# The first attention stage of an eight-stage transformer kernel: split weight load, one first norm, scores by pairs of row groups, and each tile's output taken into the next tile's attention

## What was changed

The first weights (query, key, state input, column constants) get a load of their own ahead of the rest. The first norm and the norm of its result are made from one set of moments: the stage before writes both, the first into y and the norm of the norm (with a scale of 1 + EPS and EPS squared under the root) into nb. Query copies number 4 in place of 16, each with one head of each group of 32 rows; a unit's score products contract over 32 rows, and the products of two neighbouring units, in different row groups, alternate. The stream of TensorE goes by pairs m of units: scores of 2m and 2m+1, transposes of 2m-3 and 2m-2, values of the pair m-3; four banks hold scores, and the copies of transposed probabilities have six buffers in place of two. For tile t, the output projection, gated sum and second norm are in the streams at units of tile t+1 and t+2; tile 3's stay behind the loop. The tables of Exp and Gelu are called early, and the gated sum is written as gate * attention + ((1 - gate) * ssm + y). The feed-forward part goes chunk by chunk, and its bias is the first product in the bank.

```diff
...
-    "l0attn": (("cols", 16), ("headmask", 16), ("wq", D), ("bw", 64), ("wk", D), ("wv", D), ("wg", D),
+    "l0first": (("cols", 16), ("quarter", 4), ("wq", D), ("bw", 64), ("wk", D)),
+    "l0attn": (("wv", D), ("wg", D),
                ("rows", 4 * D), ("mask", 2 * 2 * 2 * P), ("cw", D), ("wo", D), ("w1", 4 * P), ("w2", 4 * D)),
...
-WEIGHTS = ATTN_AT + max(width(n) for n in ("l0attn", "l1attn", "l2attn", "l3ffn"))
...
-LOADS = ([("l0attn", None), ("l0ffn", None), ("l0ffn_qkv_0", None), ("l0ffn_rest_0", None), ("l0ffn_rest_1", None),
+PLACE["l0first"] = ATTN_AT + width("l0attn")
+WEIGHTS = ATTN_AT + max(width("l0attn") + width("l0first"), *(width(n) for n in ("l1attn", "l2attn", "l3ffn")))
+
+
+LOADS = ([("l0first", None), ("l0attn", None), ("l0ffn", None), ("l0ffn_qkv_0", None), ("l0ffn_rest_0", None), ("l0ffn_rest_1", None),
...
+        if not add:
+            nc.scalar.activation(C.ve1[:, :], C.mv[:, :, 1], ACT.Sqrt,
+                                 bias=C.eps[:, 0:1]).then_inc(*A("in", "deviation_once"))
...
-            src, dst = (C.y, C.nb) if k == "out" else (C.x, C.y)
+            src, dst = (C.y, C.nb) if k == "out" else (C.x, C.y if add else C.nb)
...
+        if not add:
+            eng.wait_ge(*A.at("in", "deviation_once"))
+            nc.vector.reciprocal(C.rs1[:, :], C.ve1[:, :]).then_inc(*V("in", "rstd_once"))
+            eng.wait_ge(*V.last())
+            for t in range(NT):
+                nc.vector.tensor_scalar(C.y[:, t, :], C.x[:, t, :], C.mv[:, t, 0:1], C.rs1[:, t:t + 1],
+                                        ALU.subtract, ALU.mult).then_inc(*V("once", t))
...
-    hT, h2T, qm = S.sb("hT", [P, T]), S.sb("h2T", [P, T]), S.sb("qm", [P, H, T])
+    hT, h2T, qm = S.sb("hT", [P, T]), S.sb("h2T", [P, T]), S.sb("qm", [P, 4, T])
...
-    pr, pT = S.sb("pr", [P, 4, 2, 2 * P]), S.sb("pT", [P, 2, 4, P])
+    pr, pT = S.sb("pr", [P, 4, 2, 2 * P]), S.sb("pT", [P, 6, 4, P])
...
-    UP_BANKS = (3, 4, 5, 7)
-    loaded = C.loaded["l0attn"], 16
+    UP_BANKS = (0, 1, 2, 5)
+    SCORES = (0, 1, 2, 5)
+    TILE, OUT = 6, 7
+    first, loaded = (C.loaded["l0first"], 16), (C.loaded["l0attn"], 16)
+    rows_of = lambda g: slice(32 * g, 32 * g + 32)
+
+    def unit(k):
+        t, m, x = k // 8, k % 8 // 2, k % 2
+        g, u = 2 * (m % 2) + x, m // 2
+        return t, g, u
...
-        pool_norm(nc, C, S, "norm_1")
...
+            if k == 6:
+                eng.wait_ge(*A.at("ssm"))
+                eng.wait_ge(*V.at("gate"))
+                nc.gpsimd.tensor_tensor(other[:, :, :], other[:, :, :], ssm[:, :, :], ALU.mult).then_inc(*G("other", 0))
+            if k == 7:
+                eng.wait_ge(*G.at("other", 0))
+                eng.wait_ge(*y_there)
+                nc.gpsimd.tensor_tensor(other[:, :, :], other[:, :, :], C.y[:, :, :], ALU.add).then_inc(*G("other", 1))
+            if k % 8 == 7 and k > 8:
+                root(k // 8 - 1)
+        root(NT - 1)
...
-        for h in range(H // 2, H):
-            eng.wait_ge(*V.at("qT"))
-            nc.scalar.activation(qm[:, h, :], qT[:, :], ACT.Copy, scale=headmask[:, h:h + 1]).then_inc(*A("qm", h))
...
+        nc.scalar.activation(early[:, :], C.ones[:, 0:1], ACT.Exp).then_inc(*A("early"))
...
+            if k % 8 == 5 and k > 8:
+                out_of_heads(k // 8 - 1)
+            if k % 8 == 3 and k > 16:
+                affine(k // 8 - 2)
+        affine(NT - 2)
+        out_of_heads(NT - 1)
+        nc.scalar.activation(early[:, :], C.ones[:, 0:1], ACT.Gelu).then_inc(*A("early_gelu"))
+        affine(NT - 1)
...
-        dve_norm(nc, C, S, C.y, C.nb, "norm_1")
-
-        eng.wait_ge(*PE.at("Q"))
-        nc.vector.tensor_scalar(qT[:, :], C.bank(6), cols[:, BQ:BQ + 1], None, ALU.add).then_inc(*V("qT"))
-        eng.wait_ge(*V.last())
-        for h in range(H // 2):
-            nc.vector.tensor_scalar(qm[:, h, :], qT[:, :], headmask[:, h:h + 1], None, ALU.mult).then_inc(*V("qm", h))
-
...
-        nc.vector.tensor_tensor_scan(sT[0:N, :], cols[0:N, DEC:DEC + 1].to_broadcast([N, T]), C.bank(5, N),
-                                     0.0, ALU.mult, ALU.add).then_inc(*V("sT"))
-        eng.wait_ge(*A.at("tanh"))
-        nc.vector.tensor_scalar(gate[:, :, :], gate[:, :, :], 0.5, 0.5, ALU.mult, ALU.add).then_inc(*V("gate"))
+        eng.wait_ge(*first)
+        for h in range(4):
+            if h == 0:
+                eng.wait_ge(*PE.at("Q"))
+            nc.vector.tensor_scalar(qm[:, h, :], C.bank(6), cols[:, BQ:BQ + 1], quarter[:, h:h + 1], ALU.add,
+                                    ALU.mult).then_inc(*V("qm", h))
...
+        def residual(t):
+            of = lambda x: x[:, t, :]
+            eng.wait_ge(*PE.at("attn", t))
+            if t == 0:
+                eng.wait_ge(*G.at("other", 1))
+            nc.vector.tensor_tensor(of(gated), ps[:, TILE, t * P:(t + 1) * P], of(gate), ALU.mult).then_inc(*V("gated", t))
+            eng.wait_ge(*V.at("gated", t))
+            nc.vector.tensor_tensor(of(x1), of(gated), of(other), ALU.add).then_inc(*V("x1", t))
+            eng.wait_ge(*V.at("x1", t))
+            nc.vector.bn_stats(C.st[:, t, :], of(x1)).then_inc(*V("stats", t))
+            eng.wait_ge(*V.at("stats", t))
+            nc.vector.bn_aggr(C.mv[:, t, :], C.st[:, t, :]).then_inc(*V("moments", t))
+            eng.wait_ge(*V.at("moments", t))
+            nc.vector.tensor_scalar(ve[:, t:t + 1], C.mv[:, t, 1:2], EPS, None, ALU.add).then_inc(*V("var", t))
+
+        def normed(t):
+            eng.wait_ge(*G.at("rstd", t))
+            nc.vector.tensor_scalar(C.nb[:, t, :], x1[:, t, :], C.mv[:, t, 0:1], rs[:, t:t + 1],
+                                    ALU.subtract, ALU.mult).then_inc(*V("nb", t))
...
+            if k % 8 == 7 and 8 < k < K:
+                residual(k // 8 - 1)
+            if k % 8 == 1 and k > 16:
+                normed(k // 8 - 2)
+        residual(NT - 1)
+        normed(NT - 1)
...
-        eng.wait_ge(*loaded)
-        eng.wait_ge(*V.at("norm_1", NT - 1))
+        eng.wait_ge(*first)
+        eng.wait_ge(*start)
         pe_turn(nc, C, S, C.nb, 5, "hT")
         eng.wait_ge(*A.at("hT"))
         nc.tensor.matmul(C.bank(6), wq, hT[:, :], start=True, stop=True).then_inc(*PE("Q"))
+        nc.tensor.matmul(C.bank(7), wk, hT[:, :], start=True, stop=True).then_inc(*PE("K"))
         nc.tensor.matmul(C.bank(5, N), bw, hT[:, :], start=True, stop=True).then_inc(*PE("u"))
+        eng.wait_ge(*loaded)
 
         def project_rows(bank, wt, b, name):
             for t in range(NT):
@@ -581,27 +649,25 @@
                 product = nc.tensor.matmul(o, C.ident[:, :], rows[:, b, :], start=False, stop=True)
             product.then_inc(*PE(name))
...
-        def scores(k):
-
-            t, h = k // (H // 2), k % (H // 2)
-            if t == 0:
-                eng.wait_ge(*V.at("qm", h))
-                eng.wait_ge(*A.at("qm", h + H // 2))
-            if k >= 3:
-                eng.wait_ge(*A.at("exp", k - 3, 1))
-            b = k % 3
-            nc.tensor.matmul(C.bank(b), C.ident_bf[:, :], mask_bf[:, int(t > 0), :, :], start=True, stop=False)
+        def scores(m):
+
+            for k in (2 * m, 2 * m + 1):
+                if k == 3:
+                    eng.wait_ge(*V.at("sT"))
+                if k >= 4:
+                    eng.wait_ge(*A.at("exp", k - 4, 1))
+                nc.tensor.matmul(C.bank(SCORES[k % 4]), C.ident_bf[:, :], mask_bf[:, int(k >= 8), :, :],
+                                 start=True, stop=False)
             for j in range(2):
-                product = nc.tensor.matmul(ps[:, b, j * 2 * P:(j + 1) * 2 * P],
-                                           qm[:, h + j * H // 2, t * P:(t + 1) * P],
-                                           kT[:, t * P:(t + 2) * P], start=False, stop=(j == 1))
-            product.then_inc(*PE("S", k))
+                for k in (2 * m, 2 * m + 1):
+                    t, g, u = unit(k)
+                    if t == 0:
+                        eng.wait_ge(*V.at("qm", 2 * u + j))
+                    product = nc.tensor.matmul(ps[:, SCORES[k % 4], j * 2 * P:(j + 1) * 2 * P],
+                                               qm[rows_of(g), 2 * u + j, t * P:(t + 1) * P],
+                                               kT[rows_of(g), t * P:(t + 2) * P], start=False, stop=(j == 1))
+                    if j:
+                        product.then_inc(*PE("S", k))
...
-        def values(k):
-            t, h = k // (H // 2), k % (H // 2)
-            eng.wait_ge(*V.at("pT", k))
-            if k == 0:
+        def values(m):
+            eng.wait_ge(*V.at("pT", 2 * m + 1))
+            if m == 0:
 
                 eng.wait_ge(*A.at("tanh"))
+            elif m % 4 == 0:
+                eng.wait_ge(*A.at("aoT", m // 4 - 1))
             for s in range(2):
                 for j in range(2):
-                    g, c = h // 4 + 2 * j, h % 4
-                    product = nc.tensor.matmul(ps[32 * g:32 * g + 32, 7, t * P:(t + 1) * P],
```

(130 more changed lines are left out.)

33 lines of the change are left out of this document (16 added, 17 removed).

## The program it belongs to

```python
x = x + _layernorm(_L0_attn_ref(_layernorm(x), ...), axis=-1)

def _L0_attn_ref(x, ...):        # H=16 heads of 8, WIN=128, N=64
    h = _layernorm(x, ln1_g, ln1_b)
    q = heads(h @ WQ + bQ); k = heads(h @ WK + bK); v = heads(h @ WV + bV)
    scores = jnp.einsum('bhqd,bhkd->bhqk', q, k) / jnp.sqrt(jnp.float32(DH))
    allowed = (diff >= 0) & (diff < WIN)
    attn = jax.nn.softmax(jnp.where(allowed, scores, -jnp.inf), axis=-1)
    ao = jnp.einsum('bhqk,bhkd->bhqd', attn, v) ...
    attn_out = ao @ WO + bO
    # s = A * s + u_t over the rows, u = h @ Bw
    ssm_out = states @ Cw
    g = jax.nn.sigmoid(h @ Wg + bg)
    x1 = x + g * attn_out + (1.0 - g) * ssm_out
    h2 = _layernorm(x1, ln2_g, ln2_b)
    return x1 + jax.nn.gelu(h2 @ W1 + b1, approximate=False) @ W2 + b2
```

## Baseline

| stretch of the profiled core | PE busy | DVE | ACT | POOL | granted PE clock |
|---|---|---|---|---|---|
| 0 to 10 us (load, first norm) | 5.71 us | 2.52 | 1.78 | 4.61 | 1.00 |
| 10 to 20 us (second norm, turn, projections) | 3.51 | 3.40 | 0.78 | 2.03 | 0.72 |
| 20 to 30 us (projections, first scores) | 10.00 | 4.96 | 5.50 | 0.00 | 0.94 |
| 30 to 40 us (the loop begins) | 5.22 | 5.33 | 6.58 | 3.12 | 0.83 |
| 60 to 90 us (the loop) | 30.00 | 20.65 | 14.29 | 14.59 | 1.00 |
| 100 to 110 us (last values, gated sum) | 5.66 | 5.37 | 0.97 | 1.55 | 1.00 |
| 110 to 120 us (second norm, feed-forward) | 5.79 | 2.08 | 3.44 | 1.01 | 0.50 |

### Profiler output for the unedited kernel

One profiled execution on the slowest core, in us unless ns is written; L12 is line 12 of the kernel. 1 busy time (PEld: TensorE's weight loads), 2 busy tenths in 40 slices (PEclk: granted clock), 3 DMA queues, 4 the chain that ended last, 5 costly groups with the idle time before them and its releaser, 6 DMA issues. The chain is left out here.

```text
span 1154.9 us, 20975 instructions; the slowest of 8 cores (1147.7 to 1154.9 us)
## 1 busy us (share of the span) xinstructions
PE 933.1 (81%) x8289; PEld 713.6 (62%) x8289; DVE 822.5 (71%) x1690; ACT 648.2 (56%) x1371; POOL 473.1 (41%) x353
## 2 busy tenths in 40 slices
PE   6897668999999999999998799488868858768643
PEld 4675447687777768777776553367756646536532
DVE  3665377888888888888886453668734786698866
ACT  2542348988978898888877335267754412121131
POOL 2343144665656747737653000335311525384000
PEclk8999779999999999999998968789989988878975
DMA  7000110020020020110000310200004000000000
GB/s 237 2 1 1 42 57 1 2 95 2 2 95 2 26 72 2 58 39 1 2 2 2 111 46 1 71 2 1 2 1 160 1 1 20 1 0 1 1 1 9
DMA packets 4609, 33.85 MB, mean 29 GB/s; under 512 B 416, under 2 KB 1440, under 8 KB 2080
## 3 DMA queue, kind: packets, MB, share of 16 engines
q1 hardware_dynamic: 4512, 32.51, 8.5%
HBM read 32.25 MB, written 0.26 MB: 28 GB/s over the span
## 5 line engine op out<-in xcount | busy, mean ns | idle before, releaser
L1315 PE MATMUL ps<-l0ffn_wqkv_upper,l0ffn_hT 128*96 128x512 f32 (+1 forms) x384 | 134.4, 432 | 23.2 <-ACT l0ffn_pr L911 14.8
L815 POOL TENSOR_TENSOR l0ffn_rq<-l0ffn_rq,l0ffn_r 128x1024 f32<-128x1024 f32 x48 | 115.3, 2402 | 61.3 <-DVE l0ffn_r L1118 61.3
L911 ACT ACTIVATE l0ffn_pr<-ps,l0ffn_negmax,l0ffn_rn 128x96 f32<-128x96 f32 x384 | 126.7, 470 | 14.2 <-DVE l0ffn_negmax L1134 13.7
L828 POOL TENSOR_TENSOR l0ffn_pr<-l0ffn_pr,l0ffn_rec 128x768 f32<-128x768 f32 x48 | 70.6, 1472 | 135.8 <-DVE l0ffn_rec L1143 135.8
L1315 PEld LDWEIGHTS ps<-l0ffn_wqkv_upper,l0ffn_hT 128*96 128x96 f32 (+1 forms) x384 | 61.4, 182 | 45.5 <-ACT l0ffn_pr L911 25.2
L1315 PE MATMUL ps<-l0ffn_wqkv_lower,l0ffn_hT 128*128 128x512 f32 (+1 forms) x192 | 77.3, 403 | 0.0
L1114 DVE TENSOR_TENSOR l0ffn_rq<-ps,l0ffn_tables_scaled 128x1024 f32<-128x1024 f32 x48 | 58.6, 1222 | 21.1 <-ACT l0ffn_squares L890 18.5
L1149 DVE COPY l0ffn_va<-ps 96x512 f32<-96x512 f32 x96 | 63.1, 676 | 10.7 <-PE ps L1315 10.2
L1375 PE MATMUL ps<-ident,l0ffn_pr 128*96 128x128 f32 x384 | 52.5, 281 | 18.8 <-ACT l0ffn_aoT L925 18.8
L957 ACT ACT_TABLE_LOAD x48 | 61.6, 1283 | 0.9
L1100 DVE TENSOR_REDUCE l0ffn_n_or_least<-l0ffn_squares 128x16 f32<-128x1024 f32 x48 | 58.1, 1211 | 4.9 <-ACT l0ffn_squares L890 4.9
(11 more groups left out here) (470 smaller groups left out, 2545.6 us busy)
## 6 DMA issues: line engine op xcount, KB each, us to landing
weights<-in_l0ffn_qkv SPq DMA_DIRECT2D x6, 1600.0 KB, 6.8
weights<-in_l0ffn_rest SPq DMA_DIRECT2D x6, 1049.0 KB, 5.2
weights<-in_l2ffn SPq DMA_DIRECT2D x1, 2288.0 KB, 9.2
weights<-in_l3attn SPq DMA_DIRECT2D x1, 2209.0 KB, 15.9
weights<-in_l2attn SPq DMA_DIRECT2D x1, 1990.0 KB, 8.8
weights<-in_l0attn SPq DMA_DIRECT2D x1, 1712.0 KB, 9.9
weights<-in_l1ffn_qkv SPq DMA_DIRECT2D x2, 832.0 KB, 9.9
weights<-in_l1ffn_rest SPq DMA_DIRECT2D x2, 793.0 KB, 11.6
```

The source lines that it names most:

```text
L815: nc.gpsimd.tensor_tensor(rq[:, u], rq[:, u], r2[:, u % 2], ALU.add).then_inc(*G(i, "rot", u))
L828: nc.gpsimd.tensor_tensor(pr[:, n % 4], pr[:, n % 4], rec[:, n % 4, :].unsqueeze(2).to_broadcast([P, 8, NK]), ALU.mult).then_inc(*G(i, "pr ...
L911: nc.scalar.activation(pr[:, n % 4, h, :], score(n)[:, h // 4, h % 4, :], ACT.Exp, bias=nm[:, n, h:h + 1], scale=over_query(n)[:, h // 4, ...
L1315: product = nc.tensor.matmul(out, hT[:, part, at:at + n], w[:, col:col + 512], start=(k == 0), stop=(k == 2))
```

## Measured

Faster: a run takes 3.0% less time than it did.

The changed kernel takes 1132.28 us (median of 4 runs, 1128.49 to 1136.53) beside 1169.88 us for the kernel before (4 runs, 1167.8 to 1170.83): a ratio of 0.9702, 95% interval 0.9648 to 0.9755, or 29 to 41 us less. The profiled execution has a span of 1126.7 us on its slowest core (8 cores: 1115.1 to 1126.7).

What follows compares the result with a forecast made beforehand. The first stage, 127 us, was taken to pass its whole saving to the kernel, with TensorE gapless in its loop. Head 16.5, loop 9 and tail 7 make 32 us: 1169.6 - 32 = 1137.5, predicted 1138 us, range 1130 to 1148.

Steps and rivals of the forecast that it cites:

- The head: Stage start up to unit 4's scores: small load and one norm start the turn earlier; scores at 21.5 against 38.0 us.
- The copies on ScalarE: In the head: ScalarE's query copies, 5.00 us, go, as does the wait of unit 3's scores for value copies and gate.
- The loop: Units after unit 4: TensorE without gaps, 2.19 us a unit before, 1.85 after, over 26 units: 9 us less.
- the pace: Loop time a unit: TensorE would need 1.75 us, VectorE 1.6 plus about 1.8 a tile; 1.85 was taken.
- a factor of two: Loop scores: two alternating row groups overlap, so scores fall from 0.86 to 0.43 us a unit.
- The tail: After the loop: one tile's output, sum and norm in place of four, and feed-forward by chunks; together 7 us less.
- the shorter chain: Tail, from the aoT copy to the feed-forward: about 6 us in place of 11.4.
- the drain of the last pair: Tail: the last pair of units drains about 2 us later, counted against the saving.
- The way to the other side: Loop: pairs make TensorE idle at half clock, 3.1 us a unit, 28 units lose 25 us: 1172 us; slower, chance 0.02.

## Looking back

### Why the prediction was right in its sum, and where its terms were off

**The main cause of the measured outcome.** The first stage ends 31.2 us earlier (mean of 8 cores, 127.0 to 95.8 us), and the rest of the kernel is unchanged within 0.4 us. Half of that is the head: the scores of unit 4 start 15.6 us earlier on core 0, because the first products no longer wait for a second norm that itself waits for the large weight load, because TensorE so keeps its full clock, and because ScalarE's query copies no longer stand in front of the exponentials. With the two norms in a row and the wait for the large load put back, the stage lost 8.5 us, the largest single part; with the scores contracting over all 128 rows it lost 7.2 us; with 8 copies put back on ScalarE ahead of the exponentials 5.9 us; with the tiles' output, sum and second norm behind the loop 4.1 us. These make 25.7 of the 31.2 us. They are not clean parts: 0.4 of the 8.5, 1.7 of the 7.2 and 1.1 of the 5.9 us are eight first feed-forward products at a lower clock (up to 5.40 us in place of 3.70), behind waits that are those of the changed kernel, and the parts need not add up, as the next point shows. The other 5.5 us, up to 8.7 without these, were not tried apart; the feed-forward's new order is in them: from its first product to y are 9.5 us with the tiles behind the loop and 11.0 us before, and 0.6 of these 1.5 us are the first products' clock (5.56 and 6.15 us), which leaves 0.9 us for bias first and chunk by chunk.

**The head, foreseen at 16.5 us, measured 15.6.** Its mechanism was right: the turn (the transpose of the normed rows, TensorE's first real work) was to start when TensorE leaves the filler products that keep it busy, at 10.2 us; it started at 10.66, straight behind them. What the prediction left out is how the two causes hang together. Splitting the load is worth 1.5 us where there is one norm, one norm is worth 0.9 us where the load is split, both together 8.5 us. About 2.3 us of that is TensorE's clock: after 5.52 us without work the query product took 2.07 us, at full clock 1.12. The Trainium skill, "TensorE: Matmul & The Clock Gate", Part 1, says that activity releases the throttle and idle time brings it back to 1.2 of 2.4 GHz. For waits of this length the traces agree, with a granted clock of 0.56 in that stretch beside 1.00 and durations nearly double; short waits went both ways, as the tail below shows.

**The copies on ScalarE, foreseen as leaving the path.** Shown, with a turn: 5 us of such copies put back moved the first exponential by 3.4 us only, and yet the stage's end by 5.9 us, since TensorE waited 2.90 us and ran its next products at half clock, and since on five of the eight cores the tail's first products lost their clock as well, which is 1.1 of the 5.9 us.

**The loop, foreseen at 9 us, measured 4.9 (unit 4 to unit 30, core 0).** This is the term that was mis-sized, by 4 us, in two places.

First, the pace, 1.3 us of the 4: a unit with the tiles' work takes 1.90 us, not 1.85. The overlap of two row groups was put at a factor of two, 0.43 us of scores a unit. It was 0.53: eight instructions take 1.06 us where full rows take 1.73, so a factor of 1.6. The factor of two had been read from line 1365 of a later stage, whose products are quarters of the array, 64 rows by 64 columns, so that column groups alternate there as well. Besides, 0.16 us a pair goes into the borders between full-array and row-group products, where the weight load idles 0.42 us. The Trainium skill, "TensorEngine Tiling (Array Packing)", Key Properties, says that a change of tiling mode drains TensorE. The longer masks and transposes beside the row groups agree with it. Against this the transposes and values of a unit, taken in pairs, shrink from 0.53 and 0.57 to 0.51 and 0.50 us, which the prediction did not count, and the unit without the tiles' work comes to 1.81 us, not 1.75.

Second, and larger, 2.7 us: steady pace was assumed from unit 4 on. The start stumbles: units 4 to 8 take 9.8 us on core 0, before 8.9. By the order of the rows VectorE makes both gate forms (0.89 and 0.43 us) between the maxima, and TensorE waits 0.56 and 0.80 us for scaled probabilities; behind that its granted clock is 0.67 from 30 to 35 us. No run took the gate forms away, so this is read and not tried. On core 1 the same waits left the clock at 1.00, units 4 to 8 took 8.7 us, and from unit 4 to 30 it needs 6.3 us less than core 1 before. So 1.1 us of the 2.7 are the waits and 1.6 the clock that four of the eight cores lost. From unit 8 to 30 it is 42.3 us against 48.0 on core 0, 5.8 us less.

**The tail, foreseen at 7 us, measured 9.4.** The prediction's own amounts, 5.4 for the shorter chain and 3 for the feed-forward, less 2 for the drain of the last pair, make 6.4 and not 7. From unit 30's scores to the copy out of the heads it takes 1.4 us longer (10.3 against 8.9), foreseen at 2. The chain from that copy to the feed-forward went from 11.4 to 4.4 us, foreseen at 6. The feed-forward to y went from 11.0 to 7.3 us, 3.7 less, foreseen at 3, and here the step failed: the 3 us were to come from the down products by chunks while the first products might keep half clock. They did not keep it. TensorE idles 1.6 us before the last turn and not 6.7, its eight products take 3.70 in place of 6.15 us, and so 2.45 of the 3.7 us are clock and only 1.2 are the new order. With the tiles' work put behind the loop TensorE idled 4.44 us there, and the eight products took 5.56 us. But the short wait does not secure the full clock: in the five altered kernels that keep this tail, with the same wait of 1.6 us, the eight products took 5.25 to 5.40 us on 17 of 40 cores and 3.70 on the others.

**The way to the other side** was that pairs would make TensorE wait and lose its clock, at 3.1 us a unit. In the steady loop this did not happen: plain pairs take 3.61 us with no gap, at clock 1.00. Something of it is seen at the loop's start, where four of the eight cores have a granted clock of 0.66 or 0.67 from 30 to 35 us.

**The total.** 32 us were foreseen, the stage gives 31.2 in the mean (29.8 on core 0, whose parts are given above). That these are so close is in part luck: the loop gave 4 us less than foreseen and the tail 2.4 more, most of this from a clock that the prediction had left open. The profiled executions of the two kernels lie 28.2 us apart, the medians of the timed runs 37.6, with an interval of 29 to 41. What the 6 us between 31.2 and 37.6 are, the traces don't show; they lie within the interval.

### What to carry to other kernels

Where an engine's first work waits for a load and a chain that could each end earlier, undo them in combination before giving either the credit: alone 1.5 and 0.9 us, together 8.5. When a stretch is priced, add TensorE's clock to every wait in front of it, and as a range: here it turned 5.9 us of delay into 8.2, and eight products behind one and the same wait of 1.6 us took 3.70 us on some cores and 5.40 on others. So when a small part is put back to price it, look whether the difference arises where the edit is, or further on. Price an overlap of two row groups below its full factor, and count the borders with full-array products.

### What the runs showed of the hardware

- Two row groups of 32 rows, alternating, with 256 float32 columns: eight instructions in 1.06 us, against 1.73 us over full rows.
- A 512-column bf16 pair of masks goes from 0.44 to 0.54 us, and eight transposes from 0.96 to 1.02 us, when row-group products stand between them.
- The granted clock fell behind short waits too, and not every time. With the extra copies on ScalarE TensorE waited 2.90 us on core 1, and the next stretch of 5 us had 0.54. With the wait for the large load put back alone, the two cores that waited 1.74 and 2.00 us made the key product in 1.91 us, the six that waited 0.40 to 1.38 us in 1.02.
- The same waits had both outcomes on cores of one execution. With the change itself TensorE was busy 3.63 or 3.64 of the 5 us from 25 to 30 us on cores 3 and 1, with waits of 0.57 and 0.80, 0.56 and 0.80 us; from 30 to 35 us core 3 had 0.67 and core 1 had 1.00. With the extra copies, eight products behind waits of 1.60 and 0.55 us took 5.40 us on core 0, and behind 1.59 and 0.55 us 3.70 us on core 1.
